# Statistics writes on ScalarE's queue, scaling four pairs behind, main pass waiting for the last tiles at step three

### What does this kernel compute?

```python
h = h + attn_ref(layernorm(h), ...)
# attn_ref:
x = einsum('bsi,hi->bsh', x, in_W) + in_b            # 64 -> 128 features
for l in range(2):
    bx = einsum('bsh,gh->bsg', x, B_W[l]) + B_b[l]
    dx = einsum('bsh,gh->bsg', x, D_W[l]) + D_b[l]
    h  = scan over s: h = tanh(h @ A_W[l].T + bx[:, s])  # 4096 steps
    y  = einsum('bsh,gh->bsg', hs, C_W[l]) + C_b[l] + dx
    x  = layernorm(x + y) * ln_w[l] + ln_b[l]
out = einsum('bsh,oh->bso', x, out_W) + out_b
```

### Which lines change?

Each write of the rstd tile moves from SyncE's queue to ScalarE's, directly after the exponential that makes it, with one semaphore for each write in place of a shared one. In mixing `LAG` goes from 3 to 4. TensorE waits for 14 of the 16 scaled tiles before the end of the warm pass, and for all 16 behind main steps 0, 1 and 2; `over_steps` runs the odd steps of a count first and the loop behind them, for the warm pass too.

```diff
+    def send(self, act, g):
+        act.wait_ge(self.rstd, g + 1)
+        act.dma_start(self.m.spread_in[g].rearrange("a c (r n) -> (c r) a n", n=32),
+                      self.inverse[:, 64 * g:64 * g + 64].rearrange("r (a n) -> r a n", a=2)).then_inc(self.sent[g], 16)
...
             if i % 2 == 1 and i > 1:
                 self.invert(act, i // 2 - 1)
+                self.send(act, i // 2 - 1)
         self.invert(act, self.GROUPS - 1)
+        self.send(act, self.GROUPS - 1)
...
-            sp.wait_ge(self.rstd, g + 1)
-            sp.dma_start(rows.rearrange("a c (r n) -> (c r) a n", n=32),
-                         self.inverse[:, 64 * g:64 * g + 64].rearrange("r (a n) -> r a n", a=2)).then_inc(self.sent, 16)
-            sp.wait_ge(self.sent, 16 * (g + 1))
+            sp.wait_ge(self.sent[g], 16)
...
-    LAG = 3
+    LAG = 4
...
                 act.activation(inverse, inverse, ACT.Exp, scale=-0.5).then_inc(self.rstd, 1)
+                act.wait_ge(self.rstd, s + 1)
+                act.dma_start(self.m.spread_mix[s].rearrange("c (r n) -> (c r) n", n=32), inverse).then_inc(self.sent[s], 16)
...
-            sp.wait_ge(self.rstd, s + 1)
-            sp.dma_start(rows.rearrange("c (r n) -> (c r) n", n=32), self.inverse[:, 32 * s:32 * s + 32]).then_inc(self.sent, 16)
-            sp.wait_ge(self.sent, 16 * (s + 1))
+            sp.wait_ge(self.sent[s], 16)
...
-    def over_steps(self, pe, count, step):
+    def over_steps(self, pe, count, step, late=None):
+        head = count % 4
+        for k in range(1, head + 1):
+            step(k, k % 2)
+        if late is not None:
+            pe.wait_ge(*late)
         with pe.Fori(0, count // 4) as u:
-            for k in range(1, 5):
+            for k in range(head + 1, head + 5):
                 step(u * 4 + k, k % 2)
-        for k in range(count - count % 4 + 1, count + 1):
-            step(k, k % 2)
...
-        pe.wait_ge(self.inputs, COLS // 4)
+        pe.wait_ge(self.inputs, COLS // 4 - 2)
...
-        self.main_pass(pe, summed, stepped, WARM)
+        self.main_pass(pe, summed, stepped, WARM, (self.inputs, COLS // 4))
```

More of the change, by code:

```diff
@@ L1074, in __init__ @@
             (sem("in_" + n) for n in ("centred", "evicted", "squared", "variance"))
-        self.log, self.rstd, self.sent, self.scaled = (sem("in_" + n) for n in ("log", "rstd", "sent", "scaled"))
+        self.log, self.rstd, self.scaled = (sem("in_" + n) for n in ("log", "rstd", "scaled"))
+        self.sent = [sem(f"in_sent{g}") for g in range(self.GROUPS)]
         self.spread = [sem(f"in_spread{n}") for n in range(4)]
@@ L1167, in __init__ @@
             (sem("mix0_" + n) for n in ("mixed", "evicted", "squared", "variance"))
-        self.log, self.rstd, self.sent, self.scaled = (sem("mix0_" + n) for n in ("log", "rstd", "sent", "scaled"))
+        self.log, self.rstd, self.scaled = (sem("mix0_" + n) for n in ("log", "rstd", "scaled"))
+        self.sent = [sem(f"mix0_sent{s}") for s in range(self.PAIRS)]
         self.spread = [sem(f"mix0_spread{n}") for n in range(4)]
@@ L1314, in state_at, with main_pass @@
             self.hs[:, bass.ds(c, 1), self.cols[g]].rearrange("p a n -> p (a n)")
-    def over_steps(self, pe, count, step):
+    def over_steps(self, pe, count, step, late=None):
[4 more added lines that the diff above has]
+            pe.wait_ge(*late)
         with pe.Fori(0, count // 4) as u:
-            for k in range(1, 5):
+            for k in range(head + 1, head + 5):
                 step(u * 4 + k, k % 2)
-        for k in range(count - count % 4 + 1, count + 1):
-            step(k, k % 2)
-    def main_pass(self, pe, done, ready, base):
+    def main_pass(self, pe, done, ready, base, late=None):
         def step(k, par):
@@ L1333, in main_pass @@
             self.step_b(pe, g, 1, 1)
-        self.over_steps(pe, COLS - 2, step)
+        self.over_steps(pe, COLS - 2, step, late)
         for g in range(self.GROUPS):
```

### Where does the old version spend its time?

The page is one execution under the profiler, slowest core; times in us unless marked ns, Lnnn a source line. Parts: engine busy times, 40 slices in busy tenths (PEclk is TensorE's granted clock), DMA queues, the critical chain, the costliest instruction groups (busy, mean ns, idle before and its releaser), DMA issues. The chain is left out here.

```text
span 808.6 us, 23434 instructions
## 1 busy us (share of the span) xinstructions
PE 728.3 (90%) x8977; PEld 483.0 (60%) x8977; DVE 413.0 (51%) x600; ACT 472.7 (58%) x907; POOL 265.2 (33%) x284
## 2 busy tenths in 40 slices
PE   4699999999979996999797699999799899799997
PEld 3466666666645695888343288888455423366664
DVE  3699999999986520000354420000388835255555
ACT  2377777777754473666322266666488847544442
POOL 3988889898900341000000000000000047422220
PEclk9899999999999997999999989999999989799999
DMA  3023223321001330000034440000000000001111
GB/s 87 15 79 91 64 66 104 105 76 53 28 2 31 86 86 23 0 0 0 14 106 106 107 103 1 0 0 0 1 0 1 0 0 1 1 26 40 48 44 53
DMA packets 55150, 33.33 MB, mean 41 GB/s; under 512 B 25162, under 2 KB 51384, under 8 KB 55096
## 3 DMA queue, kind: packets, MB, share of 16 engines
q1 hardware_dynamic: 54358, 31.99, 14.2%
q10 hardware_dynamic: 738, 0.58, 0.3%
HBM read 20.49 MB, written 4.72 MB: 31 GB/s over the span
## 5 line engine op out<-in xcount | busy, mean ns | idle before, releaser
L1309 PE MATMUL bank<-big,wt 128*128 (+1 forms) x704 | 139.1, 280 | 0.0
L1343 ACT ACTIVATE big<-bank,dvec 128x128 f32 x256 | 94.1, 368 | 53.6 <-PE bank L1303 44.5
L966 POOL CAST halves<-big 128x512 fp32r<-128x512 f32 x16 | 9.8, 612 | 351.8 <-ACT big L955 351.5
L1303 PE MATMUL bank<-big,wt 128*128 (+1 forms) x504 | 111.0, 302 | 0.7
L1309 PEld LDWEIGHTS bank<-big,wt 128*128 128x128 f32 x704 | 109.4, 196 | 0.1
L1286 DVE TENSOR_TENSOR ring<-big,entry 128x128 f32<-128x128 f32 x4 | 1.2, 293 | 181.8 <-ACT big L1343 181.5
L770 ACT ACTIVATE big<-bank 128x1024 f32<-128x1024 f32 x64 | 65.6, 1025 | 41.0 <-PE bank L601 41.0
L1303 PEld LDWEIGHTS bank<-big,wt 128*128 128x128 f32 x504 | 77.1, 190 | 20.6 <-issue 14.9
L700 DVE TENSOR_REDUCE big<-bank 128x16 f32<-128x1024 f32 x64 | 78.0, 1219 | 9.0 <-PE bank L588 8.7
L588 PE MATMUL bank<-big 32*64 32x256 f32 x1024 | 71.0, 392 | 12.2 <-POOL big L817 8.1
L703 DVE TENSOR_TENSOR big<-bank,big 128x1024 f32<-128x1024 f32 x64 | 78.4, 1225 | 3.9
(11 more groups left out here) (164 smaller groups left out, 1308.8 us busy)
## 6 DMA issues: line engine op xcount, KB each, us to landing
big<-spread_mix SPq DMA_DIRECT2D x16, 512.0 KB, 5.0
big<-big SPq DMA_DIRECT2D x56, 128.0 KB, 2.0
big<-in_x SPq DMA_DIRECT2D x32, 128.0 KB, 2.4
big<-spread_in SPq DMA_DIRECT2D x16, 256.0 KB, 5.3
out<-big SPq DMA_DIRECT2D x32, 128.0 KB, 1.7
experts<-in_L_ffn_Wr SPq DMA_DIRECT2D x4, 512.0 KB, 4.3
const<-in_consts ACTq DMA_DIRECT2D x1, 450.0 KB, 4.3
spread_in<-wt SPq DMA_DIRECT2D x8, 32.0 KB, 5.1
```

What stands on the lines that cost most here:

```text
L1303: pe.matmul(self.bank[g][k % 2], self.w_a, state, start=False, stop=True).then_inc(done[g], 1)
L1309: pe.matmul(self.bank[g][par], self.w_b[g], x, start=True, stop=False)
L1343: act.activation(self.state_at(k, g), self.bank[g][par], self.m.ACT.Tanh, bias=self.bias).then_inc(ready[g], 1)
```

### How fast was the old version?

| what | value |
|---|---|
| time, median of 3 runs (range) | 813.24 us (812.51 to 815.69) |
| the profiled execution: own time, span | 810.34 us, 808.6 us |
| TensorE busy | 728.3 us, 90% of the span |
| VectorE, ScalarE, GpSimd busy | 413.0, 472.7, 265.2 us |
| first norm on TensorE | 246.7 to 279.1 us of the span |
| mixing on TensorE | 390.3 to 467.9 us |
| granted TensorE clock, 304 to 312 and 312 to 316 us | 0.59, 0.54 |
| broadcast in mixing, issue to landing (median) | 5.0 us for 512 KB |
| broadcast in the first norm | 5.3 us for 256 KB, two for each group |
| VectorE's wait for mixing's broadcasts, 388 to 480 us | 39.3 us in 15 waits |

### What was expected?

The prediction took a chain of small writes and large broadcasts on SyncE's queue to set the pace in both stages. Savings of 14 + 1 + 7.6 + 2 - 1 = 23.6 us gave 789.6 us, range 784 to 799.

### Faster or slower?

New time over old: 0.9714, so faster.

The changed kernel took 789.99 us (median of 4 runs, 789.17 to 791.92) against 813.13 us for the kernel before (4 runs, 812.51 to 815.69) on the same chip: a ratio of 0.9714, 95% interval 0.969 to 0.9737. The profiled execution took 791.92 us.

The account below looks back on a forecast made before the run.

Parts of the forecast that it names:

- four pairs, 14.7 us: Mixing: a lag of four pairs, 14.7 us, covers the small write and the broadcast, so VectorE should not wait.
- Mixing, 14 us plus 1 us of clock: Mixing: last variance group 14.0 us earlier, plus 1 us from less TensorE idle time and low clock behind it.
- fifteen steps at 3.67 us: Mixing: fifteen steps at the engines' pace, 55.05 us, bring the last variance group from 466.93 to 452.9.
- The chain's pace of 5.2 us: Mixing before the change: one write and broadcast pair on SyncE's queue takes about 5.2 us; engines can do 3.67.
- First norm, 7.6 plus 2 us of clock: First norm: TensorE's 7.60 us wait for the last scaled tile goes wholly, plus about 2 us of low-clock steps.
- ScalarE's 24 issues of writes, 1 us: Both stages: ScalarE pays 24 issues of 0.35 to 0.6 us, mostly in idle time; charged 1 us.
- The later wait for the last two tiles: First recurrence: waiting at step three instead of before the warm pass ends costs and brings nothing.
- The route to a slower kernel: Mixing: writes still take 5 us, pace stays 5.2 us, issues delay ScalarE's squares; 825 us, chance of slower 0.02.
- the sum, 23.6 us: Whole kernel: 14 + 1 + 7.6 + 2 - 1 = 23.6 us saved, giving 789.6 us.

### Why was the prediction right, and where it was only nearly so?

The main cause of the gain is the chain in which each broadcast waited for a small write queued behind the broadcast before it, and it was broken in two stages. In the first norm TensorE's 7.6 us wait for the last scaled tiles went; moving only that stage's writes took the kernel from 811.81 to 805.71 us. In mixing the stretch from the end of the first recurrence to the last variance matmul fell from 79.9 to 69.8 us, but only with both parts of the change: with the writes moved and three pairs of lag it took 78.8 and 79.1 us (two kernels), with four pairs and the writes not moved 76.8 us.

That the chain and not the queue was the matter: with all writes on SyncE's queue again, each issued one ahead of the broadcast before it, the kernel took 790.73 us, the changed one 789.99. The Trainium skill, page "DMA: Bandwidth & Descriptors", section "Issuing engines are not separate DMA queues", says that DMAs of all issuing engines run on the same 16 DMA engines and interleave, and that issuing from several saves only the issuing time. The traces agree that the other queue by itself buys no quicker landing: in mixing the median write landed in 3.4 to 4.8 us from ScalarE's queue (four kernels), in 4.7 from SyncE's behind a broadcast, and in 3.1 from SyncE's one ahead.

Why the lag decides. The prediction said that four pairs, 14.7 us, cover the write and the broadcast, so VectorE should not wait; it waited 26.9 us. The prediction left out the time from a pair's eviction (the copy of the mixed values out of the matmul's bank, with which a step begins) to its write: pair 2 of the changed kernel is evicted from 395.81 and its write issued at 402.64 us, 6.8 us later. With the medians of write and broadcast and the scaling of 1.2 us, one turn from eviction to scaled is 6.8 + 4.8 + 6.6 + 1.2 = 19.4 us. VectorE starts LAG + 1 evictions in one turn, since it scales pair s behind eviction s + LAG, so a step takes 19.4 / 5 = 3.9 us, by this estimate. Leaving out the eviction would have done no harm had the landing times stayed as they were before, 4.7 and 5.0 us: 6.8 + 4.7 + 5.0 + 1.2 = 17.7 us is less than five steps of 3.67 us, 18.4. What broke the cover is that the broadcasts, with more than one in flight, took 6.6 us. For the four kernels with both writes on ScalarE's queue the estimate, from medians, lies up to 0.3 us under what was measured and puts them in the right order:

| kernel | turn, us | steps in it | estimate, us | measured mean of steps 1 to 14, us |
|---|---|---|---|---|
| changed, lag 4 | 6.8 + 4.8 + 6.6 + 1.2 = 19.4 | 5 | 3.9 | 4.0 |
| writes only, lag 3 | 6.8 + 3.4 + 5.9 + 1.2 = 17.3 | 4 | 4.3 | 4.6 |
| changed, lag 3 | 6.8 + 3.5 + 6.1 + 1.2 = 17.6 | 4 | 4.4 | 4.7 |
| changed, lag 6 and six buffers | 6.8 + 4.6 + 6.6 + 1.2 = 19.2 | 7 | 2.7, so the engines' 3.67 | 3.9 |

The fifteenth step has no mixing matmuls ahead of it and takes 2.0 to 2.5 us.

The lag is not the whole shortfall. Steps 1 to 14 took 56.2 us in the changed kernel, 4.8 over fourteen times 3.67. With six pairs of lag and six buffers, where VectorE waited for no broadcast up to the twelfth pair, they took 54.5, so the turn explains about 1.6 of the 4.8 us. In what is left stand pauses of TensorE in the middle of a group of matmuls, for which the profile shows no releaser: 2.7 us in the changed kernel, 1.9 us with six pairs. Their cause stays open. In the two kernels with a lag of 3 the granted clock also fell to 0.50 for 3 to 7 us at a time inside mixing, behind waits of TensorE, which is part of why they lie 0.3 us over the estimate.

Point by point:

- Mixing, 14 us plus 1 us of clock: mis-sized. Measured 10.1 us up to the last variance matmul and 0.8 us in the warm pass behind it, 10.9 in place of 15. The term that was wrong is "fifteen steps at 3.67 us": the steps took 58.6 us, not 55.05, in part because the lag of four just missed the turn above, in part because of TensorE's pauses. The chain's pace of 5.2 us was read rightly: the kernel before went at 3.67 us for five steps and at 4.9 to 5.2 us from the seventh on.
- First norm, 7.6 plus 2 us of clock, for the wait for the last scaled tile: right in kind. Norm and recurrence fell by 7.2 us in the changed kernel and by 7.4 to 9.5 in the five others whose broadcasts no longer waited on that chain. In the changed kernel 1.9 us went into a new wait: four small VectorE operations took 2.97 us instead of 0.86 while GpSimd scaled, TensorE waited for them, and the granted clock was 0.76 in the mean in the next 7 us. With the writes of both stages moved and nothing else, the four operations missed GpSimd, took 0.86 us, and the clock stayed at 1.00; norm and recurrence then fell by 8.9 us. Which kernel meets the collision is luck: the one with only the first norm's writes moved met it too (a wait of 1.8 us, and the clock 0.76 again), and in the others at most the first of the four operations lay beside GpSimd's.
- The Trainium skill, page "SBUF — State Buffer", section "SBUF: two separate sides", says that GpSimd and those VectorE operations that use a two-port mode or two SBUF inputs share one port pair as an exclusive lock, so that the later one blocks for the whole of the other's instruction. The trace agrees: two of the four small VectorE operations took 1.35 and 1.30 us instead of 0.28, and each ended within 0.1 us of the GpSimd operation beside it.
- ScalarE's 24 issues of writes, 1 us: cost nothing that shows. They took 0.33 to 0.42 us each, and the first norm's centring matmuls spanned 29.5 us in both profiles.
- The later wait for the last two tiles, said to bring and cost nothing: right for the wait, in this kernel, where the last tile is scaled at 297.9 us and the warm pass ends near 307. Its other half, the odd steps ahead of the loop in place of behind it, was not priced: the second main pass took 74.1 to 74.4 us in the five profiles with the new order and 75.9 to 76.0 in the three with the old, and the first main pass, where the clock was full and nothing was waited for, 74.6 to 74.7 and 74.4. The 1.8 us are spread evenly over the pass, about 0.11 us for each four steps. The kernel with the writes only and the changed one with lag 3 differ by just these two parts: 803.09 and 800.45 us, on different chips. Why the order matters in one recurrence only stays open.
- The route to a slower kernel, in which the writes still take 5 us among the broadcasts' packets and the pace stays at 5.2 us, had one true half: they did take 4.8 us. The pace did not stay at 5.2 us, because several were in flight.

That the sum, 23.6 us, came so close to the measured 23.1 is in part luck. The traces hold 10.9 us where 15 were forecast, 7.2 where 8.6 (the first norm with ScalarE's 1 us taken off), and 1.8 where nothing was, 19.9 in all; untouched stretches take 1.5 of it back. The other 4.7 us are the distance of the two profiled executions from their medians, and no trace says in which stage they lie.

### What carries over to other kernels?

Where a small transfer gates a large one and both go through one queue in program order, look whether the small one is issued behind the previous large one; here, putting it one ahead on the same queue gave the same kernel time as another queue. Then count the whole turn, from the operation that frees the engine to the one that needs the data, the compute part and the landing times with several transfers in flight among it, and divide by lag + 1: a change that shortens the transfers' chain shows only where the lag covers that turn. Try both together, for each alone may look like nothing (1 and 3 us here, 10 us together).

### What did the runs show of the hardware?

Another queue than the broadcasts' did not make a 16 KB write quick in the changed kernel: 1.4 us at the least, 4.8 us in the median and 7.6 at the most beside 512 KB broadcasts.

A short gap of TensorE can be followed by a slow stretch: behind 1.9 us idle in the first norm the clock averaged 0.76 for 7 us, and behind 3.0 us without a releaser in mixing TensorE ran at 0.50, which is 1.2 of 2.4 GHz, for 6 us. In the kernel with the writes one ahead that made one step 10.5 us long. What held TensorE for the 3.0 us the profile does not say. Not every such gap costs the clock: the changed kernel stood 1.8 us before 445.2 and 1.7 us before 451.5 us, near the end of mixing, and the granted clock stayed full through both and behind them:

```profile
445.00:452.00 7.00, 4.69 (x160) 2.47 (x163) 5.46 (x7) 2.92 (x6) 0.00 (x0) 1.00 0.47 134
452.00:462.00 10.00, 8.85 (x102) 8.55 (x90) 3.21 (x3) 7.50 (x19) 0.00 (x0) 1.00 0.60 131
```
